# Axial attention with a group norm: output projection moved behind attend, transposes of x behind it

## The diff under test

Each output projection moves ahead of the raw scores behind which it stood, and so directly behind the attend of the pair that follows its own; the last of them but two leaves the end of the program for the end of the last step. The transposes of x, which also stood behind the raw scores of a first half, now end the step before, behind its output projection (in step 1 one set stays at the old place). The turned maxima now stand behind the third of the four projections of a half, where they stood behind the second: in the first half between the two gates, in the second half between the last projection of q and that of k.

```diff
--- before.py
+++ after.py
@@ -1057,6 +1057,10 @@
                 pe.wait_ge(xt_lo_rdy, it - 1)
                 lower_heads(j, g, b, first_qk_banks[j]).then_inc(qk_ps, 1)
 
+            def project_qk_last(it, b, j):
+                pe.wait_ge(qk_sb, 4 * it - 8 + j + 1)
+                heads_of(j, 1, b, first_qk_banks[j]).then_inc(qk_ps, 1)
+
             def project_qk(it, b, g):
                 for j, bank in enumerate(first_qk_banks[0:2]):
                     pe.wait_ge(qk_sb, 4 * it - 8 + 2 * (g - 1) + j + 1)
@@ -1127,11 +1131,9 @@
                 nxt, second = has_next(it), has_second(it)
 
                 raw_scores(it, b, 0)
-                if second:
-                    pe.wait_ge(qk_sb, 4 * it)
-                    transpose_x(it + 2, b)
-                if from_step(it, 2):
-                    project_out(2 * it - 3, 1)
+                if is_int(it) and it == 1:
+                    pe.wait_ge(qk_sb, 4)
+                    transpose_x(3, 1)
                 if nxt:
                     pe.wait_ge(qk_sb, 4 * it - 1)
                     project_v(b, 0, work_b)
@@ -1143,22 +1145,26 @@
                 if not nxt:
                     pe.wait_ge(gate_sb, 2 * STEPS)
                     warm_up(END_WARM_UPS, work_a[:, 0:PT])
+                else:
+                    pe.wait_ge(v_rdy, 2 * it + 1)
+                    project_gates(b, 0, work_b)
                 transpose_max(2 * it)
                 if not nxt:
                     warm_up(2, work_a[:, 0:PT])
-                for g in range(HG if nxt else 0):
-                    pe.wait_ge(v_rdy, 2 * it + 1 + g)
-                    project_gates(b, g, (work_b, work_a)[g])
+                else:
+                    pe.wait_ge(v_rdy, 2 * it + 2)
+                    project_gates(b, 1, work_a)
                 shift(2 * it)
                 sum_probs(it - 1, 1, 1)
                 attend(it - 1, 1 - b, 1, 1)
+                project_out(2 * it - 2, 0)
 
                 raw_scores(it, b, 1)
-                project_out(2 * it - 2, 0)
                 if second:
                     for j in range(2):
                         pe.wait_ge(gate_sb, 2 * it + 1 + j)
                         project_qk_part(it + 2, b, 0, j)
+                    project_qk_last(it + 2, b, 0)
                 elif nxt:
                     for half in range(2):
                         pe.wait_ge(gate_sb, 2 * it + 1 + half)
@@ -1169,7 +1175,7 @@
                 if not nxt:
                     warm_up(2, work_a[:, 0:PT])
                 if second:
-                    project_qk(it + 2, b, 1)
+                    project_qk_last(it + 2, b, 1)
                 elif nxt:
                     for g in range(HG):
                         pe.wait_ge(v_rdy, 2 * it + 3 + g)
@@ -1177,11 +1183,14 @@
                 shift(2 * it + 1)
                 sum_probs(it, 0, 0)
                 attend(it, b, 0, 0)
+                project_out(2 * it - 1, 1)
+                if has_third(it):
+                    pe.wait_ge(qk_sb, 4 * it + 4)
+                    transpose_x(it + 3, 1 - b)
 
             steps_of(pe, step)
             sum_probs(STEPS - 1, 1, 1, last_sums)
             attend(STEPS - 1, (STEPS - 1) % 2, 1, 1, last_attn)
-            project_out(2 * STEPS - 3, 1)
             project_out(2 * STEPS - 2, 0, attn_ps[:, 0])
             project_out(2 * STEPS - 1, 1, score_ps[:, 0].rearrange("p k t -> p (k t)"), last_og)
 
```

## What the kernel has to compute

```python
def _axial_attn(x, ln_g, ln_b, Wq, Wkv, Wg, bg, Wo, bo):
    b, h, w, d = x.shape                       # 1, 64, 128, 128
    xn = layer_norm(x) * ln_g + ln_b
    xf = xn.reshape(b * h, w, d)
    q = xf @ Wq
    k, v = jnp.split(xf @ Wkv, 2, axis=-1)
    q, k, v = (split_heads(q) * SCALE, split_heads(k), split_heads(v))
    attn = jax.nn.softmax(jnp.einsum('bhid,bhjd->bhij', q, k), axis=-1)
    out = jnp.einsum('bhij,bhjd->bhid', attn, v)
    out = out.transpose(0, 2, 1, 3).reshape(b * h, w, HEADS * DIM_HEAD)
    gates = jax.nn.sigmoid(xf @ Wg + bg)
    return (out * gates @ Wo + bo).reshape(b, h, w, d)

def reference(x, ...):
    return x + _axial_attn(_gn(x), ...)        # _gn: 32 groups of 4 channels
```

## Where the time went without the edit

| | before |
|---|---|
| time, median of 3 runs (lowest to highest) | 300.02 us (299.53 to 300.54) |
| time of the profiled execution | 298.52 us |
| its span | 296.8 us |
| TensorE matmul busy | 272.7 us (92%) |
| VectorE busy | 239.1 us (81%) |
| GpSimd busy | 200.4 us (68%) |
| ScalarE busy | 192.2 us (65%) |

### Its profile

One profiled execution on the slowest core, in us unless ns is written; L12 is line 12 of the kernel. 1 busy time (PEld: TensorE's weight loads), 2 busy tenths in 40 slices (PEclk: granted clock), 3 DMA queues, 4 the chain that ended last, 5 costly groups with the idle time before them and its releaser, 6 DMA issues.

```text
span 296.8 us, 10757 instructions
## 1 busy us (share of the span) xinstructions
PE 272.7 (92%) x4224; PEld 226.8 (76%) x4224; DVE 239.1 (81%) x528; ACT 192.2 (65%) x288; POOL 200.4 (68%) x195
## 2 busy tenths in 40 slices
PE   2596697689999999999999999999999999999995
PEld 2485476568887888888888888888888888788884
DVE  1398774857888898999899989998999877777885
ACT  0201336686878787888788878887888878775320
POOL 8103374999897979797979898989888766360000
PEclk9997999999999999999999999999999999999999
DMA  5980000008566666767676767676767676767001
GB/s 150 300 213 0 3 0 2 2 2 188 120 160 163 160 164 148 171 146 173 144 175 141 177 141 177 140 178 140 178 139 180 141 180 141 173 145 179 27 20 55
DMA packets 34601, 38.84 MB, mean 131 GB/s; under 512 B 4880, under 2 KB 21904, under 8 KB 34576
## 3 DMA queue, kind: packets, MB, share of 16 engines
q1 hardware_dynamic: 33168, 37.77, 53.7%
q10 hardware_dynamic: 1408, 0.72, 0.9%
HBM read 4.92 MB, written 4.19 MB: 31 GB/s over the span
## 4 chain that ended last, share of the span: by engine, by line
PE 76%; DVE 7%; ACT 5%; DMA 5%; SPq 4%; issue 3%; POOL 0%; ACTq 0%; DVEq 0%
PE work_b L927 14%; PE work_a L927 13%; PE sum_ps L1023 9%; PE score_ps L993 9%; PE sum_ps L1050 8%; PE attn_ps L1038 7%; DMA x_sb<-in_x 4%; SPq L280 3%; PE score_ps L1009 3%; PE work_a L914 2%; PE score_ps L886 2%; ACT probs L497 2%; PE score_ps L983 2%; PE work_a L877 2%; DVE qk_part L803 1%
## 5 line engine op out<-in xcount | busy, mean ns | idle before, releaser
L394 POOL TENSOR_TENSOR qk_part<-qk,qk_part 128x512 f16<-128x512 f32 x56 | 64.1, 1166 | 30.1 <-ACT qk_part L472 29.4
L711 DVE TRANSPOSE_TENSOR_REDUCE row_max<-score_ps 128x32 fp32r<-128x1024 f32 x64 | 76.2, 1228 | 6.9 <-PE score_ps L983 5.0
L497 ACT ACTIVATE probs<-score_ps,exp_scale 128x1024 f32<-128x1024 f32 x64 | 67.9, 1116 | 15.7 <-PE score_ps L1009 15.7
L1023 PE MATMUL sum_ps<-probs,sum_cols 128*32 128x128 f32 x992 | 33.5, 276 | 0.0
L1038 PE MATMUL attn_ps<-probs,v_sb 128*32 128x128 f32 x992 | 32.8, 273 | 0.0
L1050 PE MATMUL sum_ps<-wo_sb,og 128*128 128x128 f32 x240 | 32.8, 279 | 0.0
L472 ACT CAST qk_part<-qk 128x512 f16<-128x512 f32 x56 | 32.4, 638 | 0.0
L993 PE MATMUL score_ps<-stack 128*128 128x128 f16 x448 | 30.1, 220 | 0.8 <-DMA stack<-qk_part 0.4
L993 PEld LDWEIGHTS score_ps<-stack 128*128 128x128 f16 x448 | 25.1, 98 | 6.7 <-issue 4.8
L1050 PEld LDWEIGHTS sum_ps<-wo_sb,og 128*128 128x128 f32 x240 | 29.2, 192 | 0.3 <-issue 0.2
L468 ACT COPY qk<-work_b 128x512 f32<-128x512 f32 x28 | 16.4, 587 | 19.2 <-PE work_b L927 19.2
(11 more groups left out here) (160 smaller groups left out, 627.9 us busy)
## 6 DMA issues: line engine op xcount, KB each, us to landing
stack<-qk_part SPq DMA_DIRECT2D x224, 128.0 KB, 2.4
out<-y_sb SPq DMA_DIRECT2D x31, 128.0 KB, 2.0
x_sb<-in_x SPq DMA_DIRECT2D x7, 512.0 KB, 8.2
x_sb<-in_x SPq DMA_DIRECT2D x2, 256.0 KB, 5.8
w_sb<-in_L_conv_Wkv ACTq DMA_DIRECT2D x1, 256.0 KB, 7.6
w_sb<-in_L_conv_Wq ACTq DMA_DIRECT2D x1, 128.0 KB, 6.6
w_sb<-in_L_conv_Wg ACTq DMA_DIRECT2D x1, 128.0 KB, 7.1
wo_sb<-in_L_conv_Wo ACTq DMA_DIRECT2D x1, 128.0 KB, 6.9
```

What stands on the lines that cost most here:

```text
L394: nc.gpsimd.tensor_tensor(qk_part[:, b, 2 * j + 1, g], qk[:, g, j], qk_part[:, b, 2 * j, g], ALU.subtract).then_inc(qk_lo, 1)
L497: nc.scalar.activation(probs[:, pb, HALVES[half]], score_ps[:, HALVES[half]], ACT.Exp, scale=exp_scale[:, 1:2]).then_inc(probs_sb, 1)
L711: nc.vector.tensor_reduce(row_max[:, quads, 0:SUM_BLOCKS], score_ps[:, quads].rearrange("p r k (c t) -> p r (k c) t", c=SUB), AX.X, ALU.ma ...
L1023: done = nc.tensor.matmul(to[q, :], sum_cols[:, k], probs[:, pb, r, k], start=k == 0, stop=k == HEAD_ROWS - 1)
```

## Forecast, written ahead of the run

The prediction took TensorE to bound the steady steps. It summed 2 x 0.13 + 0.25 = 0.5 us a step, over 13 steps 6.5 us, less 1 us for overlap, to forecast 305.5 us, range 300.5 to 309.5.

## On the chip

Change in run time: +4.1%.

| | before | after |
|---|---|---|
| median time of 4 runs (lowest to highest) | 299.91 us (299.53 to 300.54) | 312.35 us (311.59 to 312.43) |
| ratio after to before, 95% interval | | 1.041 (1.040 to 1.043) |
| span of the profiled execution | 296.8 us | 309.9 us |
| VectorE busy | 239.1 us | 239.2 us |
| a steady step, mean of 7 | 14.91 us | 15.88 us |

The change made the kernel 12.4 us slower, and nearly evenly: a steady step is 0.97 us longer, which 13 steps of the full pattern would make 12.6 us (the last few grow by less). (The length of a step is the distance between shifts of the same half, read from the timeline: before from 115.53 to 219.88 us, after from 117.97 to 229.10.) VectorE's work is the same; what changed is who waits.

A forecast was written before the change was run, and what follows sets the result against it.

The forecast's parts named there:

- both waits of its sum: In each step: 0.13 us a half for ScalarE's first-bank copy, and about 0.25 us before the first half's output projection.
- the waits on VectorE's chain: First half, output projection behind attend: transposed sums come 2.46 us after negated maxima, TensorE needs 2.22; about 0.25 us waited.
- The small wait predicted for the transposes of x in the second half: Second half of a step: the transposes of x wait under 0.1 us for the last copy of q and k.
- the copies that come into the open: Both halves: the next projection waits for ScalarE's copy emptying the first projection's bank, 0.13 us no longer filled by turned maxima.
- the switches: TensorE's changes between groups: no cost in the sum; the rival had them 0.2 us a step cheaper, 297.4 us, faster 0.12.
- The 1 us taken off: Whole program: 1 us subtracted from the 6.5 us loss for overlap among the waits.

## Looking back

### Why the prediction had the direction and missed the size

The prediction was 305.5 us with a range of 300.5 to 309.5 and 0.78 for slower. The kernel took 312.35 us against 299.91. Slower was right, and not by luck, since both waits of its sum are in the traces; the range was missed. It put 0.5 us on a step, less 1 us in all; a steady step grew by 0.97 us.

**The main cause.** The change puts the turned maxima one projection nearer to shift, the products that subtract them: from start to start 1.74 us lay between them before and 0.94 us after. This takes away TensorE work that hid a chain on VectorE: negated maxima, then addition of the residual. The sums of the probabilities may be written only when VectorE has read the output projection of an earlier pair, which lies in the other half of the same PSUM bank (the semaphore y_rdy). VectorE adds that residual next after the negated maxima. Before, shift came 0.86 us after the negated maxima in the first half of a step, and the addition was done in time; after, shift follows them within 0.06 us, the sums wait for the addition, and shift to sums takes 0.45 to 0.65 us instead of 0.33. With the turned maxima moved alone the sums wait just as long, so the output projection's move is not needed for this; behind attend (the products of the probabilities with v) it adds a wait of its own in first halves, for the transposed sums, which VectorE makes after the same addition. With the addition moved in VectorE's order to where VectorE idles ahead of its search for the maxima, from step 2 on, and nothing else changed, the kernel took 306.31 us; its ratio to before fell from 1.041 to 1.025, so this one place in an order held 4.8 us by the ratios, 6.0 us by the medians, of the 12.4. With the addition put one place later, behind the division by the sums, it took 323.99 us in one run.

That the sums wait for a reader of the bank's other half is the program's own guard. The Trainium skill, page "PSUM — Partial Sum Buffer", section "PSUM bank collisions raise a hardware error", gives the rule for it: "Semaphore-guard PSUM by bank × quadrant (by bank is the simple version), not by address." The traces show the program keeping to it: wherever the residual comes late, the sums start about 0.15 us after its end. What happens without the guard no run here shows.

**The step that failed: the waits on VectorE's chain.** The prediction put one such wait into its sum, the output projection waiting for the transposed sums, at 0.25 us and in the first half alone. The wait of the sums for the residual it put at nothing, in both halves. Measured from the start of shift to that of the output projection, the waits come to 0.40 us in a first half (2.62 us on the mean instead of 2.22) and 0.18 us in a second (2.40), 0.58 us a step. The wait of the sums is 0.41 us of this: with the turned maxima moved alone, where no output projection stands behind attend, the distance from shift to the product behind attend grew by 0.23 us in a first half on the mean and by 0.18 us in a second.

The missing piece was the semaphore that the sums themselves wait for. It stands in the code of sum_probs, and the timeline before has its slack:

```profile
144.63 0.42 DVE L760 TENSOR_TENSOR y_sb<-sum_ps,x_sb 128x256 f32<-128x256 f32 x1
...
145.69 1.08 PE L1023 MATMUL sum_ps<-probs,sum_cols 128*32 128x128 f32 x32
```

The addition ended at 145.05 us and the sums started at 145.69, 0.64 us later, of which 0.15 us pass between addition and sums where these do wait. That leaves 0.49 us; shift came 0.80 us nearer to the negated maxima (0.86 us before, 0.06 after), and the difference is the 0.31 us by which shift to sums grew in that half.

The wait that the prediction did name was there, and its size was off too. In a first half of the kernel after the negated maxima are ready at 149.66 us and the transposed sums at 152.18, 2.52 us later where 2.46 was predicted, and the output projection starts another 0.14 us later, at 152.32. With shift 0.06 us behind the negated maxima, that makes 0.38 us by itself where 0.25 was predicted; as it overlaps with the wait of the sums, it adds 0.17 us a step to theirs. The small wait predicted for the transposes of x in the second half did not come: the last copy of q and k ended at 160.55 us, and they started at 160.92, 1.00 us behind the output projection, the same distance as in the kernel with the addition moved.

**Right: the copies that come into the open.** The prediction put 0.13 us on each half, 0.26 a step, since the turned maxima no longer fill the time in which ScalarE empties the first bank. With only the turned maxima moved and the residual taken out of the way, the kernel took 302.16 us against 298.86, and a step 0.25 us more.

**Wrong by a little: the switches.** The prediction counted nothing for the new neighbours of the output projection and took 1 us off its sum for overlap. Of the 0.97 us a step, 0.58 are the waits on VectorE and 0.25 the copies; 0.14 us are left. The trace has 0.97 to 1.00 us from the start of the output projection to that of the next product, against 0.81 to 0.87 us before, and the raw scores a few hundredths shorter. That this is what is left is a reading of these distances; no run isolated it. The 1 us taken off came from no row: 13 steps of 0.97 us make 12.6 us, and the kernel lost 12.4.

**The parts don't add.** Moving the turned maxima alone cost 5.7 us (305.23 against 299.49). Moving the output projection and the transposes but leaving the maxima behind the second projection gave 319.29 us in one run, worse than the whole change: TensorE then came to the turned maxima before the row maxima were there, 16.8 us of waits in all. The later maxima are a remedy for that wait that opens another one.

### What to carry to other kernels

Before work is taken out of a stretch in which another engine answers, follow that engine's order past the value that TensorE wants first: the next operation in its order may free a buffer that TensorE wants next, and the slack of each says how much work may go without a wait. List every semaphore that the products behind the stretch wait for, among them the guards of a shared bank, and measure each one's slack in the trace before. An operation that can run in the engine's idle time should not stand between two answers that others wait for; but look at the first steps too, where its own inputs may come late.

### What the runs showed that was not expected

GpSimd takes part in the wait of the output projection. In the first half of a step VectorE cuts x to its upper bits (L602) between the division and the transposed sums. In the kernel after it starts this cut while GpSimd's addition for the group norm (L361) runs (timeline of the two first halves):

```profile
150.12 1.28 POOL L361 TENSOR_TENSOR xg<-xg,gn_row 128x512 f32<-128x512 f32 x1
...
150.73 0.96 DVE L602 TENSOR_SCALAR xt_cut<-xt 128x512 int32<-128x512 int32 x1
...
166.00 1.28 POOL L361 TENSOR_TENSOR xg<-xg,gn_row 128x512 f32<-128x512 f32 x1
...
166.41 1.16 DVE L602 TENSOR_SCALAR xt_cut<-xt 128x512 int32<-128x512 int32 x1
```

Both cuts end 0.29 us after GpSimd's addition, though one started 0.61 us behind its start and the other 0.41. So the transposed sums, and the output projection behind them, came equally late in both kinds of first half. In the steady steps of the kernels before and after and of three others, every cut started well before the end of a GpSimd operation, lasted from 0.67 to 1.39 us and ended 0.28 or 0.29 us after that operation. With VectorE's addition of the residual moved ahead of the search for the row maxima, the cut started 0.08 us or less before the end of the GpSimd operation ahead of it, and took 0.42 us. This is read from the traces; no run moved GpSimd's operation alone.

An order that gains 0.46 us in every steady step gained nothing that could be measured (311.47 us, ratio to before 1.043 with an interval from 1.038 to 1.048, against 1.041): in one early step the moved addition waited 4.56 us for GpSimd's bias and held up the search for the maxima behind it. Leaving that step as it was brought 306.31 us instead of 311.47.

The idle time printed beside a row can be less than what a wait costs. Ahead of the sums the row says 0.24 us, while the distance of starts from shift to sums grew by 0.31 us; over the whole program the waits' table counts 1.2 us for this wait, 5 times, where the starts show it in every half of the steady steps.
